# Products that nobody reads, in TensorE's waits of a two-layer graph and expert kernel

## The edit

A helper `stay_busy(bank, n)` makes n products of a 128x128 matrix of ones with 512 columns of ones (one column read again and again) into a bank of the accumulator that nobody reads afterwards. It is called at thirteen places: around the last logits, `positions`, the first tokens and the first slot of the first routing (4, 20, 6, 18, 4 and 6 products), ahead of the second graph layer (28, 14 and 4), and in the second routing (6, 20), behind it (20) and ahead of the first output slot (3). The transposes of the biases move from behind the third tile to behind the sixth, and ScalarE's copies of them likewise.

```diff
+                def stay_busy(bank, n):
+
+                    for _ in range(n):
+                        nc.tensor.matmul(PS[:, bank, :], ones_b[:, :], ones_b[:, 0:1].broadcast_to([P, HALF]), start=True, stop=True)
+
...
                 for i in range(NT):
                     neighbours(i)
-                    if i == 2:
+                    if i == 5:
                         pe.wait_ge(cb_made, NT)
                         pe.wait_ge(bias_in, 48)
                         for m in range(3):
...
                 token_transposes(NT - 2)
                 logits(NT - 3)
+                stay_busy(5, 4)
                 token_transposes(NT - 1)
                 logits(NT - 2)
                 logits(NT - 1).then_inc(r0.logits_ps, 1)
+                stay_busy(3, 20)
                 positions(pe, r0)
+                stay_busy(3, 6)
                 pe.wait_ge(first_hots, 1)
...
                 last.then_inc(first_ps, 1)
+                stay_busy(3, 18)
...
                 pe.wait_ge(xg_in, 16)
                 x_transposes()
+                stay_busy(3, 4)
                 hidden(0)
...
                 pe.wait_ge(r0.dest_ready, 1)
+                stay_busy(6, 6)
...
+                stay_busy(4, 28)
                 pe.wait_ge(cb_seen, 1)
                 nc.tensor.transpose(PS[0:1, 5, P:2 * P], any_row, ident[:, :]).then_inc(cb_ps, 1)
                 pe.wait_ge(lo_done, split_before + 2 * DK)
+                stay_busy(4, 14)
...
                     transposes(i, mid, XN, i % 2)
                     if i == 0:
+                        stay_busy(4, 4)
                         features(0)
...
                 last.then_inc(r1.pairs_ps, 1)
+                stay_busy(3, 6)
                 positions(pe, r1)
+                stay_busy(3, 20)
...
                 rest = pe.value_load(rtab1[0:1, 0:1], min_val=T // P - 2, max_val=SLOTS1 - 2)
+                stay_busy(3, 20)
                 pe.wait_ge(x1_in, 16)
                 x1_transposes()
+                stay_busy(3, 3)
                 pe.wait_ge(mix1_in, 48 * E)
...
                 for i in range(NT):
                     if i >= 2:
                         token_copies(i - 2)
-                    if i == 3:
+                    if i == 6:
                         act.wait_ge(bias_ps, 1)
```

## The computation

```python
x = x + gnn0(layernorm(x), edges)      # x: 1024 x 512; 16384 edges
x = x + ffn0(layernorm(x))             # 8 experts, top 2
x = x + gnn1(layernorm(x), edges)
x = x + ffn1(layernorm(x))             # 8 experts, one used per token

# gnn0: norm @ (x @ W.T + b), norm = D^-1/2 (A + I) D^-1/2, A of zeros and ones
# ffn0, per token:
scores = softmax(x @ router_w + router_b); top 2 are the gates
h = x @ w1[e] + b1[e]
y += gate * ((silu(h @ wg[e] + bg[e]) * (h @ wv[e] + bv[e])) @ w2[e] + b2[e])   # hidden width 1024
# gnn1:
alpha = x @ wc; beta = x @ wn
out = alpha + segment_sum(beta[dst], src) / counts + bias
# ffn1, for the larger of the two chosen experts (width 256):
out = gelu((x @ W2[e]) * (x @ W1[e])) @ W3[e], times the sum of the two gates
```

## Baseline

| what | value |
|---|---|
| median of 3 runs | 1139.54 us (1138.05 to 1140.94) |
| profiled execution, its own time | 1138.18 us |
| span of the profile | 1136.4 us |
| mean granted TensorE clock | 0.936 |
| PE busy | 996.6 us (88%) |
| DVE busy | 645.6 us (57%) |
| ACT busy | 383.6 us (34%) |
| POOL busy | 116.7 us (10%) |

### Its profile

One profiled execution on the slowest core, in us unless ns is written; L12 is line 12 of the kernel. 1 busy time (PEld: TensorE's weight loads), 2 busy tenths in 40 slices (PEclk: granted clock), 3 DMA queues, 4 the chain that ended last, 5 costly groups with the idle time before them and its releaser, 6 DMA issues.

```text
span 1136.4 us, 29839 instructions
## 1 busy us (share of the span) xinstructions
PE 996.6 (88%) x11862; PEld 769.8 (68%) x11863; DVE 645.6 (57%) x1294; ACT 383.6 (34%) x624; POOL 116.7 (10%) x193
## 2 busy tenths in 40 slices
PE   4699895897989999998999999999999499928882
PEld 2244444777879999897999989999998244613330
DVE  6998677998884267589521222237621475663331
ACT  1243234575763165477311111136312421200000
POOL 2000010020000000000000000000000310103442
PEclk9799997898989999998999999999999599959996
DMA  4331153399884058479500000006422464273331
GB/s 144 133 145 38 38 213 115 123 354 378 318 320 172 9 179 310 152 274 330 214 9 18 18 9 18 18 20 229 138 92 85 112 205 138 94 203 111 108 105 46
DMA packets 62674, 163.00 MB, mean 143 GB/s; under 512 B 5793, under 2 KB 14433, under 8 KB 62561
## 3 DMA queue, kind: packets, MB, share of 16 engines
q1 hardware_dynamic: 52480, 133.45, 32.7%
q0 software_dynamic: 7280, 23.87, 6.9%
q10 hardware_dynamic: 2880, 5.24, 1.2%
HBM read 143.15 MB, written 20.71 MB: 144 GB/s over the span
## 4 chain that ended last, share of the span: by engine, by line
PE 54%; DVE 10%; issue 6%; DMA 6%; ACT 4%; POOL 2%; ACTq 1%; DVEq 0%; POOLq 0%
PE PS L1407 45%; DMA U<-base_rows,U 4%; PE PS L1492 4%; DVE U L440 4%; PE PS L1535 2%; ACT U L436 2%; POOL out_dram L752 1%; DVE U L1235 1%; ACT R L1816 1%; PE PS L1400 1%; DMA base_rows<-U 1%; PE PS L1486 1%; DVE R L905 1%; DMA R<-xn_tokens,U 1%; ACT R L1744 1%
## 5 line engine op out<-in xcount | busy, mean ns | idle before, releaser
L1407 PE MATMUL PS<-R,U 128*128 128x128 f16 x9600 | 552.9, 221 | 22.7 <-DVE R L876 19.1
L1407 PEld LDWEIGHTS PS<-R,U 128*128 128x128 f16 x9600 | 548.8, 99 | 28.9 <-DVE R L876 20.2
L440 DVE SCALAR_TENSOR_TENSOR U<-U 128x1024 f16<-128x1024 f32 x192 | 222.3, 1218 | 48.5 <-ACT U L436 46.9
L436 ACT ACTIVATE U<-U 128x1024 f16<-128x1024 f32 x192 | 186.6, 1050 | 76.3 <-issue 68.4
L1407 PE MATMUL PS<-U,R 128*128 128x512 f16 x480 | 107.0, 379 | 0.0
L876 DVE SCALAR_TENSOR_TENSOR R<-PS,R 128x512 f16<-128x512 f32 x20 | 13.8, 689 | 133.7 <-ACT R L1722 133.7
L1744 ACT ACTIVATE R<-PS,R 128x128 f32<-128x128 f32 x160 | 44.5, 369 | 131.2 <-PE PS L1407 131.2
L1315 PE MATMUL PS<-U,R 128*128 x312 | 74.9, 399 | 14.3 <-DVE U L836 12.9
L1407 PEld LDWEIGHTS PS<-U,R 128*128 128x128 f16 x480 | 46.0, 98 | 52.2 <-DVE R L897 0.5
L836 DVE TENSOR_SCALAR U<-R 128x1024 f16 x156 | 75.2, 482 | 0.2
L703 POOL COPY first_tok<-R 128x1 int32 x19 | 13.2, 695 | 566.5 <-PE PS L1400 549.8
(11 more groups left out here) (322 smaller groups left out, 806.9 us busy)
## 6 DMA issues: line engine op xcount, KB each, us to landing
U<-in_L_ffn_wv_dram SPq DMA_DIRECT2D x32, 1024.0 KB, 7.8
U<-in_L_ffn_w_dram SPq DMA_DIRECT2D x30, 1024.0 KB, 5.3
U<-in_L_ffn_wg_dram SPq DMA_DIRECT2D x28, 1024.0 KB, 7.7
U<-in_L_ffn_W_dram SPq DMA_DIRECT2D x24, 512.0 KB, 9.3
slots_y<-R ACTq DMA_DIRECT2D x20, 256.0 KB, 2.7
edge_counts<-R SPq DMA_DIRECT2D x16, 256.0 KB, 2.0
U<-in_L_ffn_wg_dram SPq DMA_DIRECT2D x2, 2048.0 KB, 15.1
U<-edge_counts SPq DMA_DIRECT2D x1, 4096.0 KB, 14.1
```

What stands on the lines that cost most here:

```text
L436: nc.scalar.activation(half(block, 0, range(PIECE)), piece, ACT.Copy, scale=W_UP).then_inc(hi_done, 1)
L440: nc.vector.scalar_tensor_tensor(half(block, 1, range(PIECE)), piece, W_UP, half(block, 0, range(PIECE)), ALU.mult, ALU.subtract).then_inc ...
L1407: last = nc.tensor.matmul(out, left(a), right(b), start=(start and n == 0 and a + b == 0), stop=(stop and n == len(pairs) - 1 and a == 1))
```

## On the chip

New time over old: 0.9941, so faster.

After the change the kernel takes 1132.63 us (median of 4, 1130.99 to 1133.98), beside 1138.97 us (median of 4, 1138.05 to 1140.94) for the kernel before: 6.3 us less, ratio 0.9941, 95% interval 0.9921 to 0.9962. The profiled execution took 1133.98 us, with a span of 1132.2 us and a mean granted clock of 0.956 instead of 0.936. The two profiled executions differ by 4.2 us, less than the medians. Executions of the kernel before spread from 1134.5 to 1141.2 us over all runs here, so a single pair of traces shows where time goes, and only the intervals show how much.

What follows compares the result with a forecast made beforehand. At the changed places TensorE was taken to idle behind a VectorE chain or gather and lose its clock. Terms 2.2 + 1.5 + 1.2 + 3.5 - 1.5 + 0.5 = 7.4 us less gave 1132.1 us, range 1127.5 to 1137.

Steps and rivals of the forecast that it cites:

- The bias wait: Bias transposes in a stretch TensorE sets itself: moving them removes a 2.4 us wait for a load, 2.2 us less.
- The last logits: Last logits of the first routing: 3.42 us falls to the 1.91 us of the second routing, 1.5 us less.
- the small products near them: Transposes and counting products near the first routing's last logits: about 1.2 us less, estimated by the same ratio.
- The first hidden products: First expert's hidden products: they shrink, but VectorE, busy 9.10 of 10 us, sets the pace, so 0 gain.
- The second graph layer: First feature products 5.16 to 2.75 us, next set partly: about 3.5 us less; clock fall and late fillers cost 1.5 us.
- The second routing and the outputs: Second routing and output slots: set by VectorE and transfers, so only 0.5 us less.
- The other side: Clock falls despite filling, blocks of 20 and 14 overrun by about 3 us each: 1143 us; chance of slower 0.05.

## Looking back

### Why the time fell by 6.3 us, and where the prediction was right or wrong

The forecast was 7.4 us less, 1132.1 us with a range of 1127.5 to 1137; the kernel went from 1138.97 to 1132.63 us. The main cause is that TensorE waits less and more of its work behind waits runs at full clock: the mean granted clock went from 0.936 to 0.956. In the pair of traces the moved wait gave 2.5 us, faster work in the first routing 1.4 us and faster work ahead of the second graph product 2.8 us, and 2.5 us were lost in the first output slots, 4.2 us in all. Where the other 2.1 us of the medians arise, no trace shows. Fillers are the added products that nobody reads; a lead is by how much an event comes earlier than in the trace of the kernel before. Each part gains when it stands alone: with the bias transposes moved and nothing else the kernel took 1133.74 us, with the added products and no move 1134.56 us, beside 1139.69 us before. The two gains (3.5 to 7.3 and 2.7 to 6.4 us) don't add up at their middle values to what both give together, 4.3 to 9.0 us by the interval; their lower ends do. How the gain divides between the parts to a microsecond stays open.

**The bias wait, forecast 2.2 us.** The forecast was that three transposes of the expert biases, made three tiles later, no longer keep TensorE waiting for the loads of these biases. That was right. In the trace the wait of 2.4 us is gone and later tiles start 2.5 us earlier; with the move alone that lead was still 2.1 us at the first hidden products and 2.7 at the second graph product. The price was mis-sized: the move alone gave 3.5 to 7.3 us in timed runs. The forecast priced only the idle time and put nothing for the clock behind it, which stayed at 1.00 in the one trace that it read. In an execution of the kernel with all fillers and the transposes not moved the clock went to 0.50 behind it, and the next transposes and tile took 1.8 us more. With the wait merely filled by 10 unread products, and the load still waited for, the kernel took 1135.32 instead of 1138.24 us, ratio 0.9963 to 0.9986. So a gain was to be had with the wait still there, and its idle time is not all that it cost. That this extra cost is the fall of the clock is argued, not shown: in the one trace of that kernel the clock was 1.00 behind the wait, as in the kernel before, and the lead came at the last logits. The Trainium skill, TensorE: Matmul & The Clock Gate, section "What's actually happening", says that the window in which the clock gate looks at TensorE's activity is free-running, so that the point of a change varies between runs. The traces are in line with that, with the clock behind one and the same wait of 2.0 to 2.4 us at 1.00 in one and 0.50 in another; they don't show the cause.

**The last logits, forecast 1.5 us, and the small products near them, 1.2 us.** The forecast took it that with fillers around them all of these run at full clock. The logits are right: 3.42 to 1.97 us, 1.45 us, and their transposes 1.08 to 0.66. The rest didn't come, since the clock fell all the same, behind the logits. The row of 20 fillers took 6.18 us at a clock of 0.50 at first (stretch, busy us and count of PE, PEld, DVE, ACT and POOL, granted clock, DMA share, GB/s):

```profile
183.00:185.00 2.00, 2.00 (x6) 0.68 (x5) 1.48 (x7) 1.29 (x3) 0.00 (x0) 0.50 0.33 69
185.00:187.00 2.00, 2.00 (x8) 0.78 (x7) 1.76 (x8) 1.99 (x4) 0.00 (x0) 0.68 1.06 409
187.00:188.00 1.00, 1.00 (x6) 0.46 (x5) 0.78 (x5) 0.37 (x1) 0.00 (x0) 1.00 0.80 225
```

The wait that they fill was 5.1 us in the kernel before, so the fillers overran it and the counting products started 0.8 us late (lead 4.3 us at the end of the logits, 3.5 there). The transposes ahead of the first hidden products gave 0.5 us back. Where 2.7 us were forecast for the two terms, the trace has 1.6 at the first hidden products (4.1 less the 2.5 of the moved wait). This too differs between executions. In three of the four other traces with these fillers, among them that with 12 more fillers in the first output slot, the clock stayed at 1.00 here, the same 20 took 4.51 us, and the counting products waited 0.74 us for VectorE:

```profile
182.92 4.51 PE L1281 MATMUL PS<-ones_b 128*128 128x512 bf16 x20
188.17 0.20 PE L351 MATMUL PS<-oh_b,upper_b 128*128 128x64 bf16 x1 [0.74 <-DVE oh_b L951]
```

**The first hidden products, forecast 0.** The forecast was that VectorE sets the pace there. Right: they shrank from 7.79 to 5.53 us, and TensorE then waited 3.2 us for VectorE. The lead was 4.1 us ahead of them and 3.9 behind. The first line is the kernel before, the others the kernel after:

```profile
202.04 7.79 PE L1407 MATMUL PS<-R,U 128*128 128x128 f16 x96 [1.41 <-DVE R L876]
...
197.99 5.53 PE L1416 MATMUL PS<-R,U 128*128 128x128 f16 x96 [0.55 <-DVE R L876]
206.73 0.60 PE L1448 MATMUL PS<-R 128*128 128x25 f16 x16 [3.21 <-DVE R L412]
```

**The second graph layer, forecast 3.5 less 1.5 us.** The forecast was 3.5 us from feature products at full clock and 1.5 us lost to fillers that run late. Right in each direction, 0.8 us short in sum: the lead grew from 3.9 to 6.7 us. The first feature products took 2.76 instead of 5.16 us (2.4), a later group 2.75 instead of 4.44 (1.7), transposes 0.60 instead of 1.08 (0.5). Against this the clock fell in the 4.2 us that the 28 fillers left open, the 14 behind them took 5.39 us, and the first transposes came 1.7 us later than the lead until then would have them. The later group before (first line) and after:

```profile
916.02 4.44 PE L1492 MATMUL PS<-U 128*128 128x512 f16 x12
...
911.02 2.75 PE L1503 MATMUL PS<-U 128*128 128x512 f16 x12
```

The forecast also took it that the clock is lost in the wait. In the kernel before it fell ahead of the 11.7 us wait, while TensorE was busy all the time with 128 products of one column each:

```profile
885.00:886.00 1.00, 1.00 (x46) 1.00 (x44) 1.00 (x3) 0.00 (x0) 0.00 (x0) 1.00 0.08 16
886.00:887.00 1.00, 1.00 (x44) 1.00 (x42) 0.56 (x1) 0.00 (x0) 0.00 (x0) 0.54 0.00 0
```

In the kernel after it was at 0.50 behind the same products too, so the first of the 28 fillers ran at half clock until 886 us; in two other traces with them (12 more in the first output slot, 44 instead of 28) it stayed at 1.00 there. With 44 instead of 28 fillers the trace lost 0.65 us less, and the time, 1131.79 us, can't be told from that with 28.

**The second routing and the outputs, forecast 0.5 us less.** This step failed. Down to the slot lists the lead stayed at 6.7 us, and then 2.5 us were lost by the first output row. The forecast took the chain there for one of VectorE and transfers, so that TensorE's clock would not matter. An output slot gathers its tokens, transposes them and multiplies them by the expert's first weights, the up product. In the kernel before the first up product ran at half clock for 5.56 us, and the gather of the next slot's tokens landed meanwhile:

```profile
1018.82 5.56 PE L1596 MATMUL PS<-U,R 128*128 x8 [0.99 <-DVE R L1213]
1024.47 0.66 PE L1591 MATMUL PS<-ident,R 128*128 128x128 f32 x4
...
1026.48 3.69 PE L1596 MATMUL PS<-U,R 128*128 x8
```

The fillers made it 3.69 us; TensorE then stood idle for the gather, and the clock fell after all:

```profile
1012.13 3.69 PE L1612 MATMUL PS<-U,R 128*128 x8 [0.34 <-DVE R L1213]
1018.89 0.93 PE L1607 MATMUL PS<-ident,R 128*128 128x128 f32 x4 [3.06 <-DMA R<-xn_tokens,U]
1020.53 0.68 PE L1622 MATMUL PS<-ident,R 128*128 128x128 f32 x2 [0.72 <-issue]
1021.01 6.10 PE L1612 MATMUL PS<-U,R 128*128 x8
```

The second up product took 6.10 instead of 3.69 us, and it stands ahead of the first output row in TensorE's order. The chain that ended last runs through it: "PE PS L1612 x8" for 5.89 us, where in the kernel before it ran through the write and gather of the base rows. Without the 20 and the 3 fillers around the first output slot the first up product took 5.75 us, the second 3.70 us, and no lead was lost: it grew from 7.8 to 9.3 us. The other traces fit: in all three that have these fillers and none behind the first up product the second was slow (4.96 to 6.22 us) and 0.6 to 2.5 us of lead were lost. Timed runs don't show what this is worth: without the two blocks the kernel took 1130.87 us, ratio 0.9938, beside 0.9941 with them. With 12 more fillers in the wait for the gather the second up product took 3.69 us, 0.7 us of lead was lost instead of 2.5, and the kernel took 1128.70 us (ratio 0.9915, interval 0.9893 to 0.9938). But in that trace the first up product took 5.28 us, and 2.3 us of its advance over the kernel after stood there already ahead of the 12, so its 3.9 us less are not the price of these 12 alone.

**The other side, 1143 us,** was the fall of the clock in spite of the fillers, with the blocks of 20 and 14 fillers overrunning their waits by about 3 us each. It came in part: the block of 20 overran by 0.8 us, the block of 14 by 1.7. The clock was back at 1.00 before the real work in both places, so that work got its gain all the same.

The sum came near the medians because its errors offset, which is luck. By the traces it was 0.3 us too little for the bias wait, 1.3 too much for the rest of the first routing, 0.8 too little for the second graph layer and 3.0 too much for the outputs, 3.2 us too much in all; 2.1 us that the medians gained beyond the traces brought it back to within 1.1 us.

### What to carry to other kernels

Unread products in a wait pay where TensorE sets the pace behind the wait, and best if they reach up to its end: in a rest left idle the clock was lost again (4.2 us behind 28 fillers, 2.2 us behind 44, 3.1 us at the gather). Look at what TensorE does ahead of a wait as well: the clock may have fallen before the wait begins. Before speeding up one product, look for the transfer that lands in its shadow; a faster product turned 5.56 us of slow work into 3.69 us of work, 3.1 us of idle time and a slow second product. Price a wait of about 2 us both with and without a fall of the clock, and read more than one execution before taking a single trace's clock for the rule.

### What the runs showed of the hardware

The same wait ended either way: behind the bias wait the clock stood at 1.00 in the kernel before (2.4 us idle) and at 0.50 in the kernel with products but no move (2.0 us idle). The same last logits, behind the same 1.06 us wait, took 3.42 us in one kernel and 2.11 us in another that had nothing added near them. Full busy time didn't keep the clock either: it fell from 1.00 to 0.54 in 886 to 887 us of the kernel before, while TensorE was busy throughout with products of one column.

A gain at one place is carried through 670 us of expert slots almost unchanged: the lead was 3.9 us at the first gate products and 3.9 us behind the last slot. In the other traces it changed on that way by up to 1.0 us, in either direction.
